# Filling the first attention head's operand stacks during the projection, on one Trainium2 core

## The chip, the cores and the metric

The kernel runs as one program on one core of a Trainium2 chip. A core has a matrix engine (TensorE, PE in the profile), a vector engine (DVE), a scalar engine (ACT), GpSimd (POOL) and SyncE (SP), which here issues every DMA. The metric is the device time of one execution in microseconds, given as the median of several runs. A span is the time from the first to the last instruction of the one execution that was profiled.

## The reference: one transformer block

The input x is 4096 tokens by 256 features, all in float32. The block computes causal attention with 16 heads of width 16 and then a gated feed-forward network, each with a layer normalisation of its input and of its output and a residual sum:

```python
q = split_heads(x @ w_q + b_q, D_K)
k = split_heads(x @ w_k + b_k, D_K)
v = split_heads(x @ w_v + b_v, D_V)
scores = jnp.einsum('bhsd,bhtd->bhst', q, k) * scale
scores = jnp.where(causal, -jnp.inf, scores)
attn = jax.nn.softmax(scores, axis=-1)
out = jnp.einsum('bhst,bhtd->bhsd', attn, v)
...
x = x + _layernorm(_L0_attn_ref(_layernorm(x, axis=-1), ...), axis=-1)
x = x + _layernorm(_L0_ffn_ref(_layernorm(x, axis=-1), ...), axis=-1)
```

The feed-forward part has ternary weights with a scale for each output, a width of 1024, and four matrix layers (a gated pair, two hidden layers, an output layer).

## The kernel before: three stages in a row

Each stage is a block of five instruction streams, one for each engine, written out by hand with semaphores between them. No stream begins a stage before all five have finished the one ahead; that is the barrier at a stage's end. A loop over pairs of tiles or heads stands in each stream, with its first or last pieces written out.

**Projection (`project`).** The tokens go by in 8 tiles of 512. For each, DVE normalises (`norm`), TensorE transposes (`turn`), ACT and DVE copy the result to SBUF, and TensorE multiplies by the weights of q and k (four banks) and of v (two banks). ACT rounds each q and k bank to a high part `hi`, and DVE makes the low part `lo`; both have two buffers. DVE writes v into one staging buffer `vst`, 32 columns for each head and block of 128 tokens: 16 of values, a one (which makes the sum of the weights) and 15 zeros. In each tile SP loads the x tile two ahead, waits for the last `lo`, stores `hi` and `lo` (1 MB each) to the scratch tensor `qk_parts` in HBM, waits for v and stores `vst` to `v_rows` in HBM. DVE may write `vst` again only when that store has landed (`v_stored`), and ACT and DVE may write `hi` and `lo` again when theirs have (`qk_stored`).

**Attention (`attend`).** A head works on two stacks in SBUF, `q_stack` and `k_stack`, of 128 partitions by 4096 tokens. Each has four groups of 16 rows that hold high or low parts, so that one multiplication gives all four products of the parts; the remaining rows are zero, or one for the key stack's last group. There are two pairs of stacks, for alternate heads. POOL clears all of them at the start of the projection, in six MEMSETs (lines 199 to 202). `load_stacks` fills a pair from `qk_parts` with 8 DMAs. Head 0 is special: the columns of tiles 0 to 6 are loaded while the last projection tile is computed (line 182), and those of tile 7 come straight from `hi` and `lo` (lines 165 to 169).

Each head first needs the maximum of each row of scores ("max" units: a multiplication on TensorE, line 729, and a reduction on DVE, line 649), and then the scores again with that maximum subtracted, the exponentials on ACT, and the products with v (line 752, which takes the rows of v in SBUF, `a_v`, as weights). The maxima of the next head are made beside the scores of this one. Only those of head 0 have nothing to hide behind: the 105 units of `FIRST_UNITS` run alone at the stage's start. They are three low units, 98 units of the upper half of the queries in the order of tiles 7, 6, 5, 4, a transposition, and three more.

**Feed-forward (`feed_forward`).** It reuses the stacks for its activations and takes the last 500 us or so; the change does not touch it.

Of the kernel before, what the change touches and what calls it, by code (L numbers as in the profile page):

```python
# [26 lines left out]
P = 128  # L27
S = 4096
# [46 lines left out]
ST_CR = 1  # L75
PART_Q = (0, 0, 1, 1)
PART_K = (0, 1, 0, 1)

# [13 lines left out]
def project(nc, io, qk_d, v_d, ident, causal, stacks, qk_stored, v_stored, first_loaded):  # L92


    with ExitStack() as ctx:
# [6 lines left out]
        vst = sb("vst", [P, H, CB, Q4])  # L102
# [20 lines left out]
        CLEARS = 2 + 3 * len(stacks)  # L123
# [13 lines left out]
        with nc.Block() as block:  # L137

            @block.sync
            def _(sp):  # L140
# [17 lines left out]
                def tile(pair, u, left):  # L158
                    t = pair * 2 + u
                    if left == 2:  # L160
                        load(t + 2, u)
                    hold(sp, lo_done, t * M + M + QK_CR, passed)
                    if left == 0:

                        for quad in range(len(PART_Q)):
                            to = slice(quad * Q4, quad * Q4 + DK)
                            for st, part, m in zip(stacks[0], (PART_Q[quad], PART_K[quad]), (0, KD)):
                                sp.dma_start(st[to, S - TOK:S].bitcast(F32), (hi, lo)[part][0:DK, u, m].bitcast(F32)
                                             ).then_inc(first_loaded[1], 16)
                    for part, src in ((0, hi), (1, lo)):  # L170
                        sp.dma_start(qk_v[part, :, :, bass.ds(t * TOK, TOK)],
                                     src[:, u].bitcast(F32)).then_inc(qk_stored[u], 16)
                    hold(sp, v_done, t * VP + VP + V_CR, passed)
                    sp.dma_start(v_d[:, :, bass.ds(t * CB, CB), :].rearrange("h p c e -> p h c e"),
                                 vst[:]).then_inc(v_stored, 16)
# [8 lines left out]
                tiles_in_pairs(sp, tile)  # L184

            @block.gpsimd
            def _(pool):
                for u in range(2):
                    pool.sem_inc(qk_stored[u], 32 * ST_CR)
# [7 lines left out]
                pool.wait_ge(cleared, 2)  # L197
                chain = Chain(pool, cleared, 2)
                for q_st, k_st in stacks:
                    chain.link(pool.memset(q_st[:].bitcast(F32), 0.0))  # L200
                    chain.link(pool.memset(k_st[0:3 * Q4].bitcast(F32), 0.0))
                    chain.link(pool.memset(k_st[3 * Q4:P].bitcast(F32), 1.0))

            @block.scalar
            def _(act):
# [27 lines left out]
            def _(dve):  # L233
# [28 lines left out]
                def tile(pair, u, left):  # L262
                    t = pair * 2 + u
                    dve.wait_ge(qk_stored[u], pair * 32 + 32)
# [23 lines left out]
                dve.wait_ge(cleared, 2)  # L288
# [106 lines left out]
def side_plan():  # L395
# [7 lines left out]
            for n, unit in enumerate(rest)]  # L403
# [53 lines left out]
def attend(nc, io, qk_d, v_d, attn_d, den_d, raw_d, weights, consts, front, exact, ident, causal, stacks,  # L457
           values_sb, stored, qk_stored, v_stored, first_loaded, ps):
# [5 lines left out]
    with ExitStack() as ctx:  # L464
        sb = lambda name, shape, dt=F32: ctx.enter_context(nc.sbuf_tensor("a_" + name, shape, dt))
        sem = lambda name: ctx.enter_context(nc.semaphore("a_" + name))
        v_sb = sb("v", [P, 2, NB, Q4])
# [41 lines left out]
        with nc.Block() as block:  # L509

            @block.sync
            def _(sp):
                def load_v(h, u):
                    sp.dma_start(v_sb[:, u], v_d[bass.ds(h, 1)].rearrange("a p c e -> (a p) c e")
                                 ).then_inc(v_loaded, 16)
# [27 lines left out]
                def head(h, u):  # L543
                    if not is_last(h):
                        if is_first(h):
                            for odd in range(2):
                                sp.wait_ge(qk_stored[odd], 32 * (NT // 2 + ST_CR))
# [84 lines left out]
            def _(dve):  # L632
# [71 lines left out]

                nc.vector.memset(part_max[:], LOWEST).then_inc(part_cleared, 1)
                dve.wait_ge(part_cleared, 1)
# [14 lines left out]
            def _(pe):  # L721
# [17 lines left out]
                def values(h, u, g):  # L739
# [9 lines left out]
                    for c in range(CB):  # L749
# [3 lines left out]
                                              v_sb[:, u, kb], probs[:, (g * CB + c) % N_PROBS, c0:TOK],  # L753
# [44 lines left out]
                pe.wait_ge(part_cleared, 1)  # L798
# [452 lines left out]
def build(nc, io):  # L1251

    with ExitStack() as ctx:
        dram = lambda name, shape: nc.dram_tensor(name, shape, F32, kind="Internal").ap()
        qk_d = dram("qk_parts", [2, 2 * D, S])
        v_d = dram("v_rows", [H, P, NB, Q4])
# [13 lines left out]
        first_loaded = [sem(f"first_loaded{n}") for n in range(2)]  # L1270
        project(nc, io, qk_d, v_d, ident, causal, stacks, qk_stored, v_stored, first_loaded)
# [7 lines left out]
               values_sb, stored, qk_stored, v_stored, first_loaded, ps)  # L1279
# [46 lines left out]
```

## Time and profile before

| | |
|---|---|
| median of 3 runs | 2641.88 us (2641.06 to 2642.45) |
| the profiled execution | 2637.43 us, of which the span is 2635.7 us |
| PE busy | 2535.1 us, 96% of the span |
| DVE busy | 1927.6 us, 73% |
| ACT busy | 1406.5 us, 53% |
| POOL busy | 170.2 us, 6% |
| mean granted TensorE clock | 0.976 of 2.4 GHz |

PE is the engine of the whole span: in all but the first two and a few later fortieths its slices show nine tenths or more. The change lies in the first 200 us or so, so the page's totals say little about it. What is to be read is the timeline of that stretch: which engine waits for which, and what the 16 DMA engines move meanwhile.

### The profile page before, as it was taken

What the parts mean: (1) busy time and instruction counts of PE and PEld (TensorE: products, weight loads), DVE (VectorE), ACT (ScalarE), POOL (GpSimd) and SP (SyncE); (2) the same over time, 40 slices, a digit from 0 to 9 for tenths busy, and PEclk for the clock granted to TensorE, in tenths of its full rate; (3) what the DMA queues carried; (4) which work ended last, traced back from release to release, by engine and by line L of the source; (5) the groups of instructions that cost most, each with busy time, mean ns of one, the idle gap of its engine ahead of it and who ended that gap; (6) DMA issues with size and microseconds to landing.
All of it is one profiled execution on the core that took longest, in us unless ns stands there. A gap on an engine that the chain in (4) does not pass through costs nothing. (4 is left out here: it accounts for less than half of the span.)

```text
span 2635.7 us, 46411 instructions
## 1 busy us (share of the span) xinstructions
PE 2535.1 (96%) x12866; PEld 1542.3 (59%) x12866; DVE 1927.6 (73%) x4321; ACT 1406.5 (53%) x2729; POOL 170.2 (6%) x524
## 2 busy tenths in 40 slices
PE   6799999999999999999999999999979999999998
PEld 3445555455545555555554554555358888888887
DVE  7598887788878878878887887877554766566554
ACT  1206666666666666666666666666742333323331
POOL 3000100101001010010100101001000000000000
PEclk9959999999999999999999999999989999999999
DMA  5977303023030230312303113030010000010000
GB/s 180 264 233 230 47 3 46 12 36 46 1 47 11 36 46 1 46 19 29 46 1 47 19 28 46 2 46 6 17 28 25 33 9 27 31 33 31 11 1 17
DMA packets 60990, 120.85 MB, mean 46 GB/s; under 512 B 10000, under 2 KB 41232, under 8 KB 57872
## 3 DMA queue, kind: packets, MB, share of 16 engines
q1 hardware_dynamic: 60736, 117.72, 21.1%
q8 instruction: 128, 2.10, 0.4%
q14 instruction: 126, 1.03, 0.2%
HBM read 83.09 MB, written 45.35 MB: 49 GB/s over the span
## 5 line engine op out<-in xcount | busy, mean ns | idle before, releaser
L649 DVE TENSOR_REDUCE a_part_max<-ps 128x1 f32<-128x512 f32 (+3 forms) x2176 | 1279.2, 638 | 325.0 <-PE ps L729 320.7
L616 ACT ACTIVATE a_probs<-ps 128x512 f32<-128x512 f32 (+3 forms) x2304 | 1124.0, 565 | 662.4 <-PE ps L771 662.0
L771 PE MATMUL ps<-q_stack,k_stack 128*128 128x512 f32 (+3 forms) x2304 | 929.0, 413 | 28.0 <-issue 19.5
L729 PE MATMUL ps<-k_stack,q_stack 112*128 112x512 f32 (+3 forms) x2304 | 869.9, 401 | 21.1 <-DMA k_stack<-qk_parts 18.4
L771 PEld LDWEIGHTS ps<-q_stack,k_stack 128*128 128x128 f32 x2304 | 431.3, 190 | 584.4 <-ACT a_probs L616 492.5
L752 PE MATMUL ps<-a_probs,a_v 128*32 128x512 f32 (+3 forms) x4608 | 592.7, 569 | 0.0
L729 PEld LDWEIGHTS ps<-k_stack,q_stack 112*128 112x128 f32 x2304 | 448.7, 196 | 132.8 <-DVE a_part_max L649 28.4
L1152 PE MATMUL ps<-q_stack,ffn_h 128*128 128x512 f32 x1024 | 400.7, 391 | 0.0
L1152 PE MATMUL ps<-k_stack,ffn_h 128*128 128x512 f32 x1024 | 398.7, 389 | 0.0
L593 POOL TENSOR_SCALAR_AFFINE_SELECT a_probs<-a_probs 128x128 f32<-128x128 f32 x512 | 147.8, 294 | 1756.7 <-ACT a_probs L616 1753.8
L1152 PEld LDWEIGHTS ps<-q_stack,ffn_h 128*128 128x128 f32 x1024 | 192.2, 188 | 40.0
L1152 PEld LDWEIGHTS ps<-k_stack,ffn_h 128*128 128x128 f32 x1024 | 192.2, 188 | 40.0
L972 ACT ACTIVATE f_ring<-ps,ffn_h_s 128x512 f32<-128x512 f32 x128 | 85.2, 688 | 216.6 <-PE ps L1152 216.3
L752 PEld LDWEIGHTS ps<-a_probs,a_v 128*32 128x32 f32 x4608 | 90.7, 108 | 170.8 <-issue 83.4
L1062 DVE CAST q_stack<-f_ring 128x512 fp32r<-128x512 f32 x128 | 54.3, 424 | 162.1 <-ACT f_ring L972 162.1
L654 DVE CUSTOM_DVE_ANT_0 ps<-ps,causal 128x128 f32<-128x128 f32 x512 | 142.9, 300 | 0.0
L1093 DVE SCALAR_TENSOR_TENSOR f_ring<-ps,ffn_w_s,f_ring 128x512 f32<-128x512 f32 x64 | 47.5, 750 | 90.1 <-ACT f_ring L992 53.1
L1152 PE MATMUL ps<-f_xh,ffn_w 128*128 128x512 f32 x256 | 102.1, 399 | 2.1 <-DVE f_xl L1058 2.1
L1152 PE MATMUL ps<-f_xl,ffn_w 128*128 128x512 f32 x256 | 101.8, 398 | 0.0
L1063 DVE TENSOR_TENSOR k_stack<-f_ring,q_stack 128x512 fp32r<-128x512 f32 x128 | 88.6, 692 | 4.4
L654 DVE DVE_READ_ACCUMULATOR2_ANT a_part_max<- 128x1 f32 x512 | 72.6, 142 | 0.0
L992 ACT ACTIVATE f_ring<-ps,ffn_w_s 128x512 f32<-128x512 f32 x64 | 43.5, 689 | 39.9 <-PE ps L1152 39.8
(83 smaller groups left out, 1126.4 us busy)
## 6 DMA issues: line engine op xcount, KB each, us to landing
q_stack<-qk_parts SPq DMA_DIRECT2D x60, 256.0 KB, 10.4
k_stack<-qk_parts SPq DMA_DIRECT2D x60, 256.0 KB, 12.1
qk_parts<-p_hi SPq DMA_DIRECT2D x8, 1024.0 KB, 4.2
qk_parts<-p_lo SPq DMA_DIRECT2D x8, 1024.0 KB, 6.6
v_rows<-p_vst SPq DMA_DIRECT2D x8, 1024.0 KB, 7.8
a_v<-v_rows SPq DMA_DIRECT2D x16, 512.0 KB, 17.4
ffn_h<-raw_h SPq DMA_DIRECT2D x2, 4096.0 KB, 22.2
p_xin<-in_x SPq DMA_DIRECT2D x8, 512.0 KB, 8.2
```

Of the source, the lines that this page charges most:

```text
L593: nc.gpsimd.affine_select(out=cols, in_=cols, compare_op=ALU.is_ge, fill=0.0, base=0, pattern=[[1, P]], channel_multiplier=-1).then_inc(ma ...
L616: nc.scalar.activation(probs[:, n % N_PROBS, c0:TOK], ps[:, PSUM_SCORES + n % N_SCORES, c0:TOK], ACT.Exp, scale=SCALE).then_inc(probs_made, 1)
L649: last = nc.vector.tensor_reduce(part_max[:, sb_, t0 // TOK:t0 // TOK + 1], ps[:, bank, col:col + w - on], AX.X, ALU.max)
L654: last = nc.vector.tensor_tensor_reduce(out=block_, in0=block_, in1=causal[:], scale=1.0, scalar=LOWEST, op0=ALU.add, op1=ALU.max, accum_o ...
L729: mm = nc.tensor.matmul(ps[:, bank, col:col + w], q_st[0:K_MAX, sb_ * P:(sb_ + 1) * P], k_st[0:K_MAX, t0:t0 + w], start=True, stop=True)
L752: mm = nc.tensor.matmul(ps[c * Q4:(c + 1) * Q4, PSUM_OUT + half, c0:TOK], v_sb[:, u, kb], probs[:, (g * CB + c) % N_PROBS, c0:TOK], start= ...
L771: nc.tensor.matmul(ps[:, PSUM_SCORES + n % N_SCORES, c0:TOK], k_st[:, kb * P:(kb + 1) * P], q_st[:, j * TOK + c0:(j + 1) * TOK], start=Tru ...
L972: nc.scalar.activation(ring[:, (FB + n) % N_RING], ps[:, BF + m % NF], ACT.Gelu, scale=scales[:, m:m + 1]).then_inc(gelu_done, 1)
L1062: chain.link(nc.vector.tensor_copy(dst_h, src))
L1063: nc.vector.tensor_tensor(dst_l, src, dst_h.bitcast(F32), ALU.subtract).then_inc(split_done, 1)
L1093: nc.vector.scalar_tensor_tensor(out=ring[:, m % N_RING], in0=ps[:, BF + (2 * m + 1) % NF], scalar=s2[:, m:m + 1], in1=ring[:, m % N_RING] ...
L1152: mm = nc.tensor.matmul(ps[:, bank], as_(w[:, k, m * P:(m + 1) * P]), as_(part[:, k]), start=(k == 0 and part is hi), stop=(k == w[:].shap ...
```

## The change

It does five things. (1) After each projection tile, 8 small DMAs of 16 rows by 512 columns copy that tile's part of head 0 from `hi` and `lo` into head 0's stacks, before the tile is stored to `qk_parts`; the 8 loads of tiles 0 to 6 from HBM are gone, and with them their semaphores. (2) The stacks are cleared in 48 pieces of 512 columns, head 0's first, in place of 6 of 4096 columns. (3) A row of v is 17 columns wide, in `vst`, `v_rows` and `a_v`: the 15 zeros are gone. TensorE still takes 32 columns as weights and so reads into the next row; those results are not stored. The very last 15 columns are cleared by a new small MEMSET on DVE. (4) Head 0's 98 first maxima go in the order of tiles 4, 5, 6, 7, and TensorE waits for tile 7's DMAs only at unit 70 of 105. (5) SP's loop over tiles is written out.

```diff
 ST_CR = 1
+VW = DK + 1
+TILE_STORES = 16 * (2 + 2 * len(PART_Q))
+def tile_kept(t):
+    return (t % 2, TILE_STORES * (t // 2 + 1 + ST_CR))
...
-        vst = sb("vst", [P, H, CB, Q4])
+        vst = sb("vst", [P, H, CB, VW])
...
-                def tile(pair, u, left):
-                    t = pair * 2 + u
-                    if left == 2:
+                def tile(t):
+                    u = t % 2
+                    if t + 2 < NT:
                         load(t + 2, u)
                     hold(sp, lo_done, t * M + M + QK_CR, passed)
-                    if left == 0:
-                        for quad in range(len(PART_Q)):
-                            to = slice(quad * Q4, quad * Q4 + DK)
-                            for st, part, m in zip(stacks[0], (PART_Q[quad], PART_K[quad]), (0, KD)):
-                                sp.dma_start(st[to, S - TOK:S].bitcast(F32), (hi, lo)[part][0:DK, u, m].bitcast(F32)
-                                             ).then_inc(first_loaded[1], 16)
+                    if t == 0 or t == NT - 1:
+                        sp.wait_ge(cleared, CLEARS + (3 * NT if t else 0))
+                    for quad in range(len(PART_Q)):
+                        to = slice(quad * Q4, quad * Q4 + DK)
+                        for st, part, m in zip(stacks[0], (PART_Q[quad], PART_K[quad]), (0, KD)):
+                            sp.dma_start(st[to, t * TOK:(t + 1) * TOK].bitcast(F32),
+                                         (hi, lo)[part][0:DK, u, m].bitcast(F32)).then_inc(qk_stored[u], 16)
...
-                    if left == 1:
-                        sp.wait_ge(cleared, CLEARS)
-                        for odd in range(2):
-                            sp.wait_ge(qk_stored[odd], 32 * (NT // 2 + ST_CR - odd))
-                        load_stacks(sp, qk_d, 0, stacks[0], slice(0, S - TOK), first_loaded[0])
...
-                pool.memset(vst[:, :, :, DK + 1:Q4], 0.0).then_inc(cleared, 1)
-                pool.memset(vst[:, :, :, DK:DK + 1], 1.0).then_inc(cleared, 1)
+                pool.memset(vst[:, :, :, DK:VW], 1.0).then_inc(cleared, 1)
...
+                    for t in range(NT):
+                        cols = slice(t * TOK, (t + 1) * TOK)
+                        chain.link(pool.memset(q_st[:, cols].bitcast(F32), 0.0))
+                        chain.link(pool.memset(k_st[0:3 * Q4, cols].bitcast(F32), 0.0))
+                        chain.link(pool.memset(k_st[3 * Q4:P, cols].bitcast(F32), 1.0))
...
-                    act.wait_ge(qk_stored[u], pair * 32 + 32)
+                    act.wait_ge(qk_stored[u], pair * TILE_STORES + TILE_STORES)
...
-FIRST_UNITS = ([("max", 0, u) for u in max_units(1)[:HEAD_START // 2]] + [("max", 0, u) for u in max_units(0)]
+FIRST_UNITS = ([("max", 0, u) for u in max_units(1)[:HEAD_START // 2]]
+               + [("max", 0, u) for u in sorted(max_units(0), key=last_tile)]
+N_EARLY = sum(unit[0] == "max" and last_tile(unit[2]) < NT - 1 for unit in FIRST_UNITS[:-1 - HEAD_START // 2])
...
-        v_sb = sb("v", [P, 2, NB, Q4])
+        v_sb = sb("v", [P, 2, NB * VW + Q4 - VW])
...
+                nc.vector.memset(v_sb[:, :, NB * VW:], 0.0).then_inc(part_cleared, 1)
...
-                                              v_sb[:, u, kb], probs[:, (g * CB + c) % N_PROBS, c0:TOK],
+                                              v_sb[:, u, kb * VW:kb * VW + Q4], probs[:, (g * CB + c) % N_PROBS, c0:TOK],
...
-                pe.wait_ge(first_loaded[0], 16 * LOADS)
+                for t in (NT - 3, NT - 2):
+                    odd, count = tile_kept(t)
+                    pe.wait_ge(qk_stored[odd], count)
                 for n, unit in enumerate(FIRST_UNITS):
-                    if n == HEAD_START // 2:
-                        pe.wait_ge(first_loaded[1], 16 * LOADS)
+                    if n == N_EARLY:
+                        odd, count = tile_kept(NT - 1)
+                        pe.wait_ge(qk_stored[odd], count)
```

How the instructions stand, at three places. On POOL, at the program's start, before (`p_vst` is the staging buffer of v):

```order
L192 MEMSET p_vst 128x64x15
L193 MEMSET p_vst 128x64
L200 MEMSET q_stack 128x4096
L201 MEMSET k_stack 96x4096
L202 MEMSET k_stack 32x4096
L200 MEMSET q_stack 128x4096
```

and there now:

```order
L194 MEMSET p_vst 128x64
L203 MEMSET q_stack 128x512
L204 MEMSET k_stack 96x512
L205 MEMSET k_stack 32x512
L203 MEMSET q_stack 128x512
L204 MEMSET k_stack 96x512
```

The clearing is the same area in pieces of an eighth, and one MEMSET of v is gone. On SP, one tile in the middle of the projection, before (`p_hi` and `p_lo` are the two parts, `qk_parts` and `v_rows` lie in HBM):

```order
L155 ISA [waits p_normed]
L155 DMA p_xin<-in_x 128x4x256
L61 ISA
L171 ISA [waits p_lo_done]
L171 DMA qk_parts<-p_hi 128x4x512
L171 ISA
L171 DMA qk_parts<-p_lo 128x4x512
L61 ISA
L174 ISA [waits p_v_done]
L174 DMA v_rows<-p_vst 128x16x128
```

and there now:

```order
L162 DMA p_xin<-in_x 128x4x256 [waits p_normed]
L176 DMA q_stack<-p_hi 16x512 [waits p_lo_done]
L176 DMA k_stack<-p_hi 16x512
L176 DMA q_stack<-p_hi 16x512
L176 DMA k_stack<-p_lo 16x512
L176 DMA q_stack<-p_lo 16x512
L176 DMA k_stack<-p_hi 16x512
L176 DMA q_stack<-p_lo 16x512
L176 DMA k_stack<-p_lo 16x512
L179 DMA qk_parts<-p_hi 128x4x512
L179 DMA qk_parts<-p_lo 128x4x512
L182 DMA v_rows<-p_vst 128x16x68 [waits p_v_done]
```

Eight DMAs now stand ahead of the tile's stores, and v's store is narrower. On TensorE, at the start of the attention stage, before (`first_loaded0` counts the loads of tiles 0 to 6):

```order
L319 MATMUL p_ps<-p_wv,p_xT 128x256 x3
L137 UNCONDITIONAL_BRANCH
L720 UNCONDITIONAL_BRANCH [waits barrier_Pool_Activation_PE_DVE_SP_release]
L729 MATMUL ps<-k_stack,q_stack 128x512 [waits first_loaded0,a_part_cleared]
L729 MATMUL ps<-k_stack,q_stack 128x512 x2
```

and there now:

```order
L325 MATMUL p_ps<-p_wv,p_xT 128x256 x3
L144 UNCONDITIONAL_BRANCH
L735 UNCONDITIONAL_BRANCH [waits barrier_Pool_Activation_PE_DVE_SP_release]
L744 MATMUL ps<-k_stack,q_stack 128x512 [waits qk_stored0,qk_stored1,a_part_cleared]
L744 MATMUL ps<-k_stack,q_stack 128x512 x2
```

The first unit now waits for the stores and copies of tiles 5 and 6 in place of the eight loads.

## Rows read from the trace of the kernel before

**Rows 1.** The page: busy tenths of the 16 DMA engines, in 40 slices of 66 us.

```profile
DMA  5977303023030230312303113030010000010000
```

**Rows 2.** Timeline of the start: start us, us, engine, line, operation, count, [idle before].

```profile
1.90 0.20 POOL L193 MEMSET p_vst<- 128x64 f32 x1
2.16 3.51 POOL L200 MEMSET q_stack<- 128x4096 f32 x1
...
5.37 0.43 SPq L151 DMA_DIRECT2D causal<-in_causal  x1
...
6.75 2.51 DVE L248 TENSOR_SCALAR p_var<-p_mv 128x4 f32<-128x4 f32 x1
...
9.75 13.99 DVE L254 TENSOR_SCALAR p_xn<-p_xin,p_mv,p_rstd 128x256 f32<-128x256 f32 x4
...
23.89 1.94 PE L298 MATMUL p_ps<-ident,p_xn 128*128 128x128 f32 x8 [23.89 <-DVE p_xn L254]
```

**Rows 3.** Windows: from:to, length, busy us by engine, PEclk, DMA share, GB/s.

```profile
59.80:71.00 11.20, 11.20 (x42) 6.91 (x41) 8.36 (x24) 3.34 (x6) 0.00 (x0) 1.00 1.01 325
61.50:65.00 3.50, 3.50 (x12) 1.96 (x11) 2.42 (x10) 0.00 (x0) 0.00 (x0) 1.00 1.03 378
67.00:68.60 1.60, 1.60 (x5) 0.71 (x4) 1.60 (x4) 0.69 (x1) 0.00 (x0) 1.00 1.04 290
26.00:27.00 1.00, 0.19 (x1) 0.20 (x2) 1.00 (x3) 0.46 (x1) 0.00 (x0) 1.00 1.04 370
```

**Rows 4.** Timeline of SP's DMA issues in the projection.

```profile
37.41 0.41 SPq L171 DMA_DIRECT2D qk_parts<-p_hi  x1
...
41.02 0.37 SPq L174 DMA_DIRECT2D v_rows<-p_vst  x1
...
64.05 3.60 SPq L155 DMA_DIRECT2D p_xin<-in_x  x1
...
116.58 0.63 SPq L168 DMA_DIRECT2D q_stack<-p_hi  x1
...
123.36 0.37 SPq L174 DMA_DIRECT2D v_rows<-p_vst  x1
```

**Rows 5.** Timeline of TensorE and DVE between the stages.

```profile
113.88 3.62 PE L319 MATMUL p_ps<-p_wv,p_xT 128*128 128x256 f32 x16
132.90 1.62 PE L729 MATMUL ps<-k_stack,q_stack 112*128 112x512 f32 x3 [15.40 <-DMA k_stack<-qk_parts]
...
124.27 0.30 DVE L705 MEMSET a_part_max<- 128x288 f32 x1 [5.98 <-PEq L137]
133.77 1.89 DVE L649 TENSOR_REDUCE a_part_max<-ps 128x1 f32<-128x512 f32 x3 [9.20 <-PE ps L729]
135.98 17.30 DVE L649 TENSOR_REDUCE a_part_max<-ps 128x1 f32<-128x512 f32 x29 [0.32 <-PE ps L729]
```

**Rows 6.** DMA issues, first 200 us: out<-in, count, KB each, us to landing.

```profile
v_rows<-p_vst SPq DMA_DIRECT2D x8, 1024.0 KB, 7.8
...
causal<-in_causal SPq DMA_DIRECT2D x1, 32.0 KB, 4.3
```

**Rows 7.** DMA packets from 129.4 to 132.4 us, mostly copies of 16 rows.

```profile
DMA packets 222, 0.23 MB, mean 77 GB/s; under 512 B 110, under 2 KB 110, under 8 KB 222
...
q1 hardware_dynamic: 222, 0.23, 72.2%
```

**Rows 8.** Timeline of DVE: last `lo` of tiles 0 and 7, tile 7's v copies.

```profile
36.43 0.75 DVE L267 SCALAR_TENSOR_TENSOR p_lo<-p_ps,p_bqk,p_hi 128x512 fp32r<-128x512 f32 x1 [0.96 <-ACT p_hi L219]
...
114.80 0.75 DVE L267 SCALAR_TENSOR_TENSOR p_lo<-p_ps,p_bqk,p_hi 128x512 fp32r<-128x512 f32 x1 [0.97 <-ACT p_hi L219]
116.17 0.76 DVE L276 TENSOR_TENSOR p_vst<-p_ps,p_bv 128x256 f32<-128x256 f32 x2 [0.62 <-DMA v_rows<-p_vst]
117.53 0.76 DVE L276 TENSOR_TENSOR p_vst<-p_ps,p_bv 128x256 f32<-128x256 f32 x2 [0.60 <-PE p_ps L319]
```

**Rows 9.** The page, groups: TensorE's loads of v as weights.

```profile
L752 PEld LDWEIGHTS ps<-a_probs,a_v 128*32 128x32 f32 x4608 | 90.7, 108 | 170.8 <-issue 83.4
```

More of the change, by code:

```diff
@@ L175, in tile @@
                                  vst[:]).then_inc(v_stored, 16)
[L176 to L184 removed]
+                for t in range(NT):
+                    tile(t)
             @block.gpsimd
@@ L188, in _, with clear @@
                 for u in range(2):
-                    pool.sem_inc(qk_stored[u], 32 * ST_CR)
+                    pool.sem_inc(qk_stored[u], TILE_STORES * ST_CR)
                 pool.sem_inc(v_stored, 16 * ST_CR)
-                pool.memset(vst[:, :, :, DK + 1:Q4], 0.0).then_inc(cleared, 1)
-                pool.memset(vst[:, :, :, DK:DK + 1], 1.0).then_inc(cleared, 1)
[L197 to L202, printed above, removed]
+                pool.memset(vst[:, :, :, DK:VW], 1.0).then_inc(cleared, 1)
+                pool.wait_ge(cleared, 1)
+                chain = Chain(pool, cleared, 1)
+                def clear(stack):
+                    q_st, k_st = stack
+                    for t in range(NT):
+                        cols = slice(t * TOK, (t + 1) * TOK)
+                        chain.link(pool.memset(q_st[:, cols].bitcast(F32), 0.0))
+                        chain.link(pool.memset(k_st[0:3 * Q4, cols].bitcast(F32), 0.0))
+                        chain.link(pool.memset(k_st[3 * Q4:P, cols].bitcast(F32), 1.0))
+                clear(stacks[0])
+                clear(stacks[1])
             @block.scalar
@@ L414, with last_tile @@
 assert NU % N_SIDE == 0 and TILES % N_PROBS == 0 and TILES % N_SCORES == 0
-FIRST_UNITS = ([("max", 0, u) for u in max_units(1)[:HEAD_START // 2]] + [("max", 0, u) for u in max_units(0)]
+def last_tile(unit):
+    return max(piece[0] for piece in unit) // CB
+FIRST_UNITS = ([("max", 0, u) for u in max_units(1)[:HEAD_START // 2]]
+               + [("max", 0, u) for u in sorted(max_units(0), key=last_tile)]
                + [("turn", 0, 0)] + [("max", 0, u) for u in max_units(1)[HEAD_START // 2:HEAD_START]])
+N_EARLY = sum(unit[0] == "max" and last_tile(unit[2]) < NT - 1 for unit in FIRST_UNITS[:-1 - HEAD_START // 2])
 assert len(FIRST_UNITS) % N_SIDE == 0
@@ L457, in attend @@
 def attend(nc, io, qk_d, v_d, attn_d, den_d, raw_d, weights, consts, front, exact, ident, causal, stacks,
-           values_sb, stored, qk_stored, v_stored, first_loaded, ps):
+           values_sb, stored, qk_stored, v_stored, ps):
     with ExitStack() as ctx:
@@ L545, in head @@
                         if is_first(h):
-                            for odd in range(2):
-                                sp.wait_ge(qk_stored[odd], 32 * (NT // 2 + ST_CR))
+                            for t in (NT - 2, NT - 1):
+                                odd, count = tile_kept(t)
+                                sp.wait_ge(qk_stored[odd], count)
                         else:
@@ L1255, in build @@
         qk_d = dram("qk_parts", [2, 2 * D, S])
-        v_d = dram("v_rows", [H, P, NB, Q4])
+        v_d = dram("v_rows", [H, P, NB, VW])
         attn_d = dram("attn_rows", [D, S])
@@ L1269, in build @@
         qk_stored, v_stored = [sem(f"qk_stored{u}") for u in range(2)], sem("v_stored")
-        first_loaded = [sem(f"first_loaded{n}") for n in range(2)]
-        project(nc, io, qk_d, v_d, ident, causal, stacks, qk_stored, v_stored, first_loaded)
+        project(nc, io, qk_d, v_d, ident, causal, stacks, qk_stored, v_stored)
         ps = ctx.enter_context(nc.psum_tensor("ps", [P, 8, TOK], F32))
```

21 lines of the change are left out of this document (11 added, 10 removed).

## The prediction

> **What bounds the kernel now.** TensorE is busy for 96% of the span, and once head 0's first maxima are done it hardly idles again. Whatever brings that point forward comes off the time whole. I read the views in the order in which the first 200 us run, since nothing later has an instruction added or moved.
>
> The slices of DMA time come first [rows 1]: the engines are full only in the second slice, 66 to 132 us. So there, and nowhere else, a DMA more or less can cost time.
>
> The timeline of the start shows the first loss [rows 2]. DVE's small TENSOR_SCALAR of `p_var` lasts 2.51 us and the four of `p_xn` 13.99 us together, 3.5 us each, which is the 3.51 us of one POOL MEMSET: one DVE operation gets through at the end of each MEMSET. TensorE begins at 23.89 us, released by `p_xn`.
>
> In the steady tile both TensorE and the DMA engines are full: 11.20 us busy of 11.20, and a DMA share of 1.01 [rows 3]. Landing times do not grow from tile to tile, so TensorE sets the 11.2 us, but the DMA engines have nothing left. SP shows it too: its x load lasts 3.60 us as an issue, held up behind the v store [rows 4].
>
> Last, the gap between the stages [rows 5]: TensorE ends the projection at 117.50 us and starts the first unit at 132.90, held by a load of `k_stack`. The barrier was open earlier, since DVE's MEMSET of the new stage ran at 124.27. From then on DVE goes without pause, some 0.6 us a unit; its 17.30 us row of 29 reductions starts at 135.98.
>
> **The change part by part.** Numbers are of the profiled execution (2637.43 us: span 2635.7 and 1.7 around it); the median of the runs lies 4.45 us above it, and I move my result by that.
>
> *Clearing in pieces.* A MEMSET of 64 columns takes 0.20 us and one of 4096 takes 3.51 [rows 2], so 512 columns take some 0.57. `p_var` then waits at most 0.57 and ends near 7.4 us, not 9.26; the square root and reciprocal take the 0.49 us that lie between 9.26 and 9.75, so `p_xn` starts near 7.9 and needs 4 x 0.57 = 2.3 us. TensorE starts at 10.4 in place of 23.89: 13.5 us earlier. That is allowed by the weights: the last load was issued at 5.37 + 0.43 [rows 2] and took 4.3 [rows 6], so all is there at 10.1, and the first projection comes 2.9 us after the first transposition. The 48 pieces last until some 30 us; tile 1's `p_xn`, at most one piece each, has a whole tile of slack. If DVE gained nothing the price is the 13.5; if no operation waited at all, 1.5 us more would be won.
>
> *Eight small DMAs in each tile.* At the end of the last tile such issues take SP 0.59 to 0.63 us [rows 4], so 4.7 us come ahead of each tile's stores. SP had 3.6 us of blocked issue and waits in its tile, so its own time just fits. What the DMA engines pay: between 129.4 and 132.4 us they moved 112 packets of 2 KB of this kind and 110 tiny ones in 72.2% of 16 x 3.0 us [rows 7], 34.7 us, so at most 0.31 us a packet. I take 0.28; the lower bound is 0.09, an ordinary 2 KB packet (16 x 2048 bytes at 378 GB/s, rows 3). Eight packets on each engine: 2.2 us a tile.
>
> *Value rows of 17.* A v store is 2048 packets, 128 on each engine, of 512 bytes before and 272 now. The old price: the tile's 1.01 x 11.2 = 11.3 us, less q and k (2.10 MB at 378 GB/s, share 1.03: 5.7 us) and x (0.52 MB at 370, share 1.04: 1.5 us), leaves 4.1 us, 32 ns a packet [rows 3]. In its clean stretch a 512 byte packet costs 16 x 512 / 290 x 1.04 = 29 ns and a 2 KB one 89, so a line through both gives 20 ns at 272 bytes, and with the same 32/29 some 22. The trace has no write of under 512 bytes, so the bounds are 15 ns (by bytes) and, from the row of 512, 32 ns; a dearer one is a rival below. I take 22, 2.8 us a tile.
>
> Here a rule speaks against the change. The Trainium skill, "DMA: Bandwidth & Descriptors", Specifications, names 512 bytes as the smallest transfer at full rate and says that below it the DMA engine reads, modifies and writes. By the line the sum stands as below; by the rule, taken as twice the 32 ns, it would turn into a loss, and this is the third rival. No row here shows which holds.
>
> *The new tile.* 5.7 + 1.5 + 2.8 + 2.2 = 12.2 us of DMA time, over 1.01: 12.1 us against TensorE's 11.2. So the DMA engines become the bound of the projection, and v's landing is what comes late: DVE waits for `v_stored` before it copies v, and the next normalisation and `lo` stand behind that on DVE. It waited so once before, 0.62 us in tile 7 [rows 8].
>
> *The path to the first unit.* Tile 0's last `lo` ended at 37.18 [rows 8] and now ends at 23.7. SP issues its q and k stores 0.23 + 4.7 us later, at 28.6 (before: 37.41 [rows 4]). The v store of tile 0 landed at 41.02 + 7.8 = 48.8 [rows 4, 6], 1.6 us after 37.41 + 5.7 + 4.1; so now at 28.6 + 5.7 + 2.8 + 1.6 = 38.7. Six more tiles at 12.1, less one x load (five stand between, not six): tile 6's v store lands at 109.8. DVE then copies tile 7's v, 2.1 us (116.17 to 118.29, rows 8), SP issues its last store by 112.4, and the barrier and the MEMSETs take 1.0 us (123.73 to 124.57 before, and a second small one): first unit at 113.4. The first reduction follows 0.87 us later and three take 1.8 us, so the fourth starts at 116.1 where it was 135.98 [rows 5]. The sum is 19.9 us. Without the DMA bound SP's last issue would come 7.2 us after tile 7's last `lo` (102.05), at 109.4: the most to be won is 22.9.
>
> *The rest, at nothing.* TensorE's new wait at the first unit is for tiles 5 and 6, whose stores stand ahead of tile 6's v in the queue, so it ends before the barrier; behind it are all the units. The wait at unit 70 comes 42 us (70 x 0.6) after the start, when tile 7's DMAs have landed for 30 us; the order by tile serves that alone and moves no count. ACT's and DVE's wait for ten DMAs in place of two rests on the same landings, some 6 us ahead of need. The weights' 15 columns are hidden or not by the matter of the fourth rival.
>
> **The rivals.**
>
> *A 272 byte packet costs what a 512 byte one does* (for it: most of a small packet may be fixed cost; against it: 29 ns to 89 ns between 512 bytes and 2 KB is nearly by bytes). 10 ns x 128 x 7 tiles = 9 us less: 10.9 won, 2631 us.
>
> *The clearing still holds DVE* (POOL's next piece takes its turn first each time; against it: one DVE operation came through at every boundary). Then only 19.9 - 13.5 = 6.4 us are won: 2635.5. The Trainium skill, "SBUF — State Buffer", Who interferes with whom, gives the shared port to whichever instruction starts first, for the whole instruction; by that a wait ends with one piece, and I give this rival little.
>
> *Short writes are dear.* Each v store waits on itself, DVE behind it, and the projection behind DVE. Each nanosecond above 22 costs 0.9 us, so the point of no change is 22 + 19.9/0.9 = 44 ns, 1.4 times the old packet. A short write that first reads what it overwrites moves its bytes twice; at twice the old price, 64 ns, 42 ns x 0.9 = 37.6 us go, 17.7 more than is won: 2660, slower than before. For it: nothing so small is written in this trace; against: the line.
>
> *Loads of v at steps of 68 bytes are slower.* 4608 loads at 108 ns [rows 9]; they hide under matmuls now, and 4.3 ns each, exposed, would undo the gain. At the 190 ns of a full load, all exposed, 378 us would be lost; at nothing, none. Nothing speaks for it but the odd step.
>
> **How the numbers follow.** Forecast, packet 15 to 27 ns: 0.50, 2641.88 - 19.9 = 2622 us, own range 2618 to 2627. Packet as before (27 to 38 ns): 0.22. Clearing still holds: 0.05. Packet 38 to 50 ns, about no change: 0.08; above, slower: 0.11. Loads of v slower: 0.04. Faster by over 0.2% (5.3 us, about what a measurement here tells from none) has 0.50 + 0.22 + 0.05 = 0.77, within 0.08, slower 0.15. The range of 2617 to 2643 goes from the most that can be won, and a little, to packets of some 47 ns; it leaves out the dear writes and slow loads.
>
> **What would show it.** TensorE's first transposition near 10.4 us and `p_xn` at some 2.3 us. Tiles 12.1 us apart, with DVE idle for `v_rows` in nearly each. The v store landing later than 7.8 us after its issue. The first unit near 113 us, right behind the barrier, and no wait at unit 70. The stretch after head 0's maxima as long as before. Wrong it is if tiles stay at 11.2 us, if they pass 13, or if the head loop changes its length.

## The result, and the profile after

The changed kernel takes 2630.23 us (median of 6 runs, 2628.88 to 2633.44), the kernel before in the same comparison 2641.47 (6 runs, 2639.61 to 2642.94). The ratio is 0.9959, 95% interval 0.9947 to 0.9972: 11.2 us faster, where 19.9 were forecast. The profiled executions lie closer together, 2632.21 us (2.0 above that median) against 2637.43 (4.0 below), so gains below are counted by ratios and mechanisms are read from traces. The profiled pair alone is only 5.2 us apart.

The start went as forecast. Timeline of the changed kernel's start, which answers to [rows 2] (start us, us, engine, line, operation):

```profile
1.33 0.53 POOL L203 MEMSET q_stack<- 128x512 f32 x1
...
6.79 0.32 DVE L254 TENSOR_SCALAR p_var<-p_mv 128x4 f32<-128x4 f32 x1
...
7.59 2.62 DVE L260 TENSOR_SCALAR p_xn<-p_xin,p_mv,p_rstd 128x256 f32<-128x256 f32 x4
...
10.36 1.94 PE L304 MATMUL p_ps<-ident,p_xn 128*128 128x128 f32 x8 [10.36 <-DVE p_xn L260]
```

A piece of clearing lasts 0.53 us and each `p_xn` 0.65, so VectorE now waits for one piece at a time, and TensorE starts 13.5 us earlier than at 23.89. The Trainium skill, "SBUF — State Buffer", Who interferes with whom, says of a VectorE operation that uses the ports shared with GpSimd that whichever of the two issues first keeps them for its whole instruction. The trace agrees, before (3.50 us for each `p_xn` beside MEMSETs of 3.51) and after.

The end of the projection shows the loss. First the start of head 0's scores on TensorE, in the kernel before and in the changed one; then VectorE and TensorE between the stages, answering to [rows 5]:

```profile
200.76 0.80 PE L771 MATMUL ps<-q_stack,k_stack 128*128 128x512 f32 x1 [1.32 <-DMA q_stack<-a_neg_rows]
...
193.55 0.80 PE L786 MATMUL ps<-q_stack,k_stack 128*128 128x512 f32 x1 [1.31 <-DMA q_stack<-a_neg_rows]
```

```profile
121.76 1.42 DVE L282 TENSOR_TENSOR p_vst<-p_ps,p_bv 128x256 f32<-128x256 f32 x4 [4.46 <-DMA v_rows<-p_vst]
125.63 0.08 DVE L719 MEMSET a_v<- 128x30 f32 x1 [2.46 <-PEq L144]
125.73 0.30 DVE L720 MEMSET a_part_max<- 128x288 f32 x1
```

```profile
126.08 9.61 PE L744 MATMUL ps<-k_stack,q_stack 112*128 112x512 f32 x16 [6.84 <-DVE a_part_max L720]
```

The first unit starts at 126.08 us: 6.8 us before the old 132.90, and 12.7 behind the forecast 113.4. It stands right behind the barrier and the two MEMSETs, as forecast; but tile 6's v store, which frees the staging buffer for tile 7's values, lands at 121.76 where 109.8 was worked out. The scores of head 0 begin at 193.55, 7.2 us earlier than before, and from there to the end both take about as long (2436.9 us, 2434.9 before).

Between the two lie the tiles. VectorE's waits from 20 to 135 us, and SyncE's timeline of one tile, answering to [rows 8] and [rows 4]:

```profile
DVE p_vst L282 <- DMA v_rows<-p_vst: 31.7, 7, 5.9
```

```profile
58.44 5.61 SPq L162 DMA_DIRECT2D p_xin<-in_x  x1
64.15 0.57 SPq L176 DMA_DIRECT2D q_stack<-p_hi  x1
...
68.56 0.59 SPq L176 DMA_DIRECT2D k_stack<-p_lo  x1
69.20 0.58 SPq L179 DMA_DIRECT2D qk_parts<-p_hi  x1
69.82 0.51 SPq L179 DMA_DIRECT2D qk_parts<-p_lo  x1
70.47 1.00 SPq L182 DMA_DIRECT2D v_rows<-p_vst  x1
71.60 5.64 SPq L162 DMA_DIRECT2D p_xin<-in_x  x1
```

VectorE waits for `v_rows` in seven tiles, 31.7 us in all. SyncE does not wait at all in this tile: its issues follow each other without a gap for 71.60 - 58.44 = 13.16 us. The eight copies take 5.0, the three stores 2.4, and the x load 5.6, since it is held up behind the v store: 3.60 us before [rows 4], 5.61 now. From one landing of v to the next it is 13.0 to 13.5 us, not 12.1.

Windows, columns as in [rows 3]: the round that ends where these lines begin their copies, SyncE's first copies, and the stretch from the next tile's last copy to its stores.

```profile
51.04:64.15 13.11, 11.22 (x41) 6.66 (x40) 8.17 (x23) 3.12 (x6) 0.00 (x0) 1.00 0.99 262
...
64.15:66.00 1.85, 1.85 (x9) 1.37 (x8) 0.00 (x0) 0.00 (x0) 0.00 (x0) 1.00 1.22 153
82.00:84.00 2.00, 2.00 (x6) 0.84 (x5) 2.00 (x7) 0.00 (x0) 0.00 (x0) 1.00 0.40 87
```

A share of 0.99 over the tile looks like DMA engines that are simply full. The two short windows say otherwise: for a while the packets' times add up to 1.22 of the engines' time while only 153 GB/s move, and then the engines stand more than half empty, at 0.40. TensorE does its 11.2 us in 13.1.

The short writes are cheap. From 63.0 to 64.1 us only packets of v moved; the DMA view of that window:

```profile
DMA packets 937, 0.25 MB, mean 232 GB/s; under 512 B 937, under 2 KB 937, under 8 KB 937
...
q1 hardware_dynamic: 937, 0.25, 97.6%
```

16 x 1100 ns x 0.976 / 937 is 18.3 ns for a 272-byte packet, against 29 for one of 512 bytes in its clean stretch [rows 3] and 89 for one of 2 KB; a straight line through those two gives 20. The Trainium skill, "DMA: Bandwidth & Descriptors", Specifications, has a transfer below 512 bytes read, modified and written; the trace shows no price for it: the packet below that size costs a little less than the line gives, not more. The measurement decides.

And the loads of v as weights are as before [rows 9]:

```profile
L767 PEld LDWEIGHTS ps<-a_probs,a_v 128*32 128x32 f32 x4608 | 91.1, 108 | 171.1 <-issue 86.7
```

### The profile page after: what moved, and what is told of

Same layout as the page of the kernel before. It is cut to its first block and busy times, and to the rows that moved or that the text cites. A ratio compares the mean times of both kernels' runs of the same rounds, so it can differ in the third digit from the quotient of the medians.

```text
span 2630.5 us, 46430 instructions
## 1 busy us (share of the span) xinstructions
PE 2540.9 (97%) x12866; PEld 1544.0 (59%) x12866; DVE 1914.4 (73%) x4322; ACT 1405.3 (53%) x2729; POOL 173.6 (7%) x565
## 5 line engine op out<-in xcount | busy, mean ns | idle before, releaser
L744 PE MATMUL ps<-k_stack,q_stack 112*128 112x512 f32 (+3 forms) x2304 | 869.8, 401 | 10.5 <-DVE a_part_max L720 6.8
```

The source lines that it names most:

```text
L744: mm = nc.tensor.matmul(ps[:, bank, col:col + w], q_st[0:K_MAX, sb_ * P:(sb_ + 1) * P], k_st[0:K_MAX, t0:t0 + w], start=True, stop=True)
```

## The experiments

Theory A: SyncE's queue, in which the eight copies stand ahead of the stores, sets the tile. Theory B: the transfers themselves take 13 us. Theory C: the single staging buffer for v closes the loop. Each run was compared with runs of the kernel before on the same chip. "First unit" is the start of head 0's first multiplication in the profiled execution.

| Kernel | Median us | Ratio to before, 95% interval | First unit |
|---|---|---|---|
| changed kernel | 2630.23 | 0.9959 [0.9947, 0.9972] | 126.08 |
| stores ahead of copies | 2622.74 | 0.9931 [0.9917, 0.9944] | 117.12 |
| no copies | 2611.29 | 0.9893 [0.9877, 0.9908] | 106.36 |
| rows 32 wide | 2635.28 | 0.9982 [0.9973, 0.9991] | 130.25 |
| six large clears | 2641.30 | 1.0003 [0.9994, 1.0012] | 137.03 |
| two v buffers | 2629.73 | 0.9967 [0.9955, 0.9978] | 124.39 |
| stores first, x early, two v | 2623.30 | 0.9942 [0.9929, 0.9956] | 117.72 |
| copies issued by ACT | 2664.78 | 1.0108 [1.0092, 1.0123] | 139.83 |
| before, with small clears | 2625.48 | 0.9955 [0.9941, 0.9969] | 119.98 |
| copies made by GpSimd | 2615.79 | 0.9911 [0.9896, 0.9926] | 108.24 |
| order undone | 2631.14 | 0.9968 [0.9956, 0.9981] | 124.79 |
| x three ahead | 2627.47 | 0.9955 [0.9941, 0.9969] | 124.03 |
| x three ahead, two v | 2628.44 | 0.9957 [0.9943, 0.9970] | 125.56 |

The gains follow the first unit to within some 4 us, with one exception (ACT's, below). So the question is mainly what moves that start; differences of a few microseconds between medians decide nothing.

### Stores ahead of the copies

```diff
+for part, src in ((0, hi), (1, lo)): ...   # q and k stores
 for quad in range(len(PART_Q)): ...        # eight copies
-for part, src in ((0, hi), (1, lo)): ...
```

> In each tile SP issues the two stores of q and k ahead of the eight small copies, in place of behind them; nothing else differs from the changed kernel. Theory A (SP's order: the tile takes 13.2 us because the eight copies take SP 5 us to issue, begin only when the x load behind the v store has been accepted, and leave the DMA engines half empty meanwhile): the engines now move q and k while the copies are issued, the tile falls to between 11.2 and 12.1 us, TensorE's waits for p_xn (1.6 to 2.2 us a tile) mostly go, the first unit of maxima comes 7 to 13 us earlier than the 126.1 us of the changed kernel, and the time falls by as much: 2617 to 2624. Theory B (DMA work: the tile is as long as the DMA engines need for its packets, in whatever order): the tile stays at 13.1 to 13.3 us and the time at 2630 within 3 us.

Measured 0.9931, its interval clear of the changed kernel's: 0.0028 x 2641, some 7 us more won. SyncE's timeline and a window of one tile:

```profile
84.65 1.64 SPq L179 DMA_DIRECT2D q_stack<-p_hi  x1
86.33 1.21 SPq L179 DMA_DIRECT2D k_stack<-p_hi  x1
```

```profile
53.30:65.40 12.10, 11.42 (x41) 6.83 (x40) 8.03 (x24) 3.12 (x6) 0.00 (x0) 1.00 1.00 289
```

The same transfers now fit in a tile of 12.1 us, at 289 GB/s in place of 262 (283 and 286 in neighbouring tiles): theory B falls as it stood. The first four copies' issues are held up instead (1.1 to 1.7 us each where one takes 0.59), but the stores issued just ahead of them move meanwhile (397 GB/s from 74.5 to 80.5 us).

### No copies

The eight copies are left out, so head 0's stacks stay as cleared.

> The eight small copies of each tile are left out, so head 0's stacks hold no q and k and its result is not computed; every wait and every other DMA stays. Theory A: SP's chain is 5 us a tile shorter, TensorE sets the tile at 11.2 us, the first unit comes some 17 us earlier (near 109 us, 7 tiles by 2.0 us and the last tile's 5 us of issue less what overlaps), time 2611 to 2618. Theory B, with copies at 0.15 to 0.28 us a packet and so 1.2 to 2.2 us of DMA work a tile: the tile falls by that to 11.2 to 12.0 us, first unit 6 to 13 us earlier plus the last tile's 5 us, time 2613 to 2622. A theory that short rows of v hold the projection back: tile stays near 13 us, only the last tile's 5 us are won, time 2625.

TensorE does tiles of 11.2 us, and the first unit waits 2.19 us only:

```profile
106.36 0.98 PE L739 MATMUL ps<-k_stack,q_stack 112*128 112x512 f32 x3 [2.19 <-DMA qk_parts<-p_hi]
```

By the ratios the copies cost (0.9959 - 0.9893) x 2641 = 17 us where they stand, and 10 behind the stores. The forecast allowed 7 x 0.9 us of longer tiles and 4.7 us of issue ahead of the last stores, 11 us. That is close to the 10 of the other order, in which, though, no copy stands ahead of the last stores of q and k; so the agreement proves little.

### Two buffers for v

```diff
-vst = sb("vst", [P, H, CB, VW])
+vst = sb("vst", [P, 2, H, CB, VW])
```

with a semaphore for each buffer.

> The changed kernel with two staging buffers of v in place of one, so that DVE waits for the v store of two tiles ago; SP's order as in the changed kernel. Theory A (SP is the bound: its issues fill the whole 13.2 us of a tile, copies 5.0, stores 2.3, the x load held up 5.6): DVE's waits of 4.5 us for v_rows go, SP stays as busy as it was, the tile stays at 13.0 to 13.2 us, first unit within 2 us of 126, time 2627 to 2631. Theory C (the one buffer closes the loop: v lands, DVE copies, normalises, makes lo, SP stores): the tile falls to 12.1 us or less, first unit 7 us or more earlier, time 2623 or less.

0.9967: no gain. VectorE's waits for `v_rows` are gone, and in their place it now waits for x (20 to 135 us), 18.1 us in all where it was 31.7:

```profile
DVE p_stats L249 <- DMA p_xin<-in_x: 18.1, 5, 5.7
```

Theory C falls as the sole cause.

### The x load three tiles ahead

```diff
-if t + 2 < NT: load(t + 2, u)
+if t == 0: load(2, 0)
 hold(sp, lo_done, t * M + M + QK_CR, passed)
+if t + 3 < NT: load(t + 3, 1 - u)
```

> The load of x is issued three tiles ahead, right behind the wait for lo and so ahead of the copies, and no longer behind the store of the values; the copies stay ahead of the stores of q and k. Theory A: SyncE's block of 5.6 us at the x load goes, and what is left of its chain in a tile (copies 5.0, three stores 2.1, x load 0.6 to 2, waits) lets the tile be 12.1 to 12.5 us; first unit 117 to 120, 2621 to 2626. If not the x load's place but the copies ahead of the stores set the tile (the stores and v still come late, and VectorE waits for v_rows as before), the time stays at 2628 to 2631.

SyncE's timeline and VectorE's waits:

```profile
69.46 0.57 SPq L181 DMA_DIRECT2D qk_parts<-p_hi  x1
...
70.70 1.02 SPq L184 DMA_DIRECT2D v_rows<-p_vst  x1
76.72 0.76 SPq L162 DMA_DIRECT2D p_xin<-in_x  x1
77.53 0.61 SPq L178 DMA_DIRECT2D q_stack<-p_hi  x1
```

```profile
DVE p_vst L284 <- DMA v_rows<-p_vst: 34.7, 7, 7.1
```

The block of 5.6 us is gone and SyncE is idle from 71.7 to 76.7, waiting for `lo`. The time is that of the changed kernel (0.9955 against 0.9959), and VectorE waits for v no less than before. So SyncE's busy time is not what sets the tile; theory A in that form missed.

### Both: x three ahead and two v buffers

> Both earlier edits in one kernel: the value rows alternate between two buffers, and the load of x goes three tiles ahead, behind the wait for lo. The copies stay ahead of the stores of q and k. Each edit alone left the tile at 13 us: with two value buffers VectorE waited for x, with the early x load it waited for the value store. Theory A, sharpened: two loops pass through SyncE's queue behind the eight copies (value store to value buffer, x load to x buffer), both some 13.2 us long, and each hides the other; with both cut nothing waits for the order of SyncE, transfers may pile up, the DMA engines are never short of work, and the tile falls to what their work takes, 12.1 us, as in the two runs with stores first; TensorE reaches the end of the projection at 104 to 112, first unit 116 to 119, 2621 to 2624 us. Rival D: it is the copies themselves, in whatever order, that leave the DMA engines at part of their rate while they are issued; then tiles stay at 13 on SyncE, the first unit comes at 122 to 126 and the time is 2627 to 2630 us.

A miss again: 2628.44 us, the time that the rival had (its cause, the copies "in whatever order", is not borne out by the runs with the stores first). Hardly any engine waits for the v buffer or for x now. TensorE does tiles of 11.2 us until 90 us, and then ACT waits for a buffer of `hi`, 18.0 us in three places (waits of all engines, 20 to 130 us):

```profile
ACT p_hi L228 <- DMA qk_parts<-p_lo: 18.0, 3, 9.6
```

SyncE lags behind, and what it is held up by has moved on to the next issue in the queue, where there is no x load left to be first:

```profile
98.56 1.02 SPq L184 DMA_DIRECT2D v_rows<-p_vst  x1
99.69 5.70 SPq L178 DMA_DIRECT2D q_stack<-p_hi  x1
105.44 0.58 SPq L178 DMA_DIRECT2D k_stack<-p_hi  x1
```

From the v store at 71.36 to that at 123.58 are four tiles, 13.1 us each on average. Here, too, the issue behind the v store is held for some 5.6 us, x load or copy.

### Stores first, x early and two v buffers

The same two edits, with the stores ahead of the copies.

> Three edits together: q and k stores ahead of the copies, the x load ahead of both (three tiles ahead, since its buffer is free then), two staging buffers of v. Theory A: nothing on SP stands behind the v store any more, and DVE does not wait for it; the tile falls below the 12.1 us of the run with the stores first, to the DMA engines' own work of 11.3 to 11.9 us; first unit at 111 to 115 us, time 2614 to 2620. If DMA work were 12.2 us as the prediction summed it, or if the port-limited copies held the queue: the tile stays at 12.0 to 12.2 us, first unit at 116 to 118, time 2621 to 2624.

2623.30 us, no better than the order of the stores alone. TensorE ends the projection at 103.9 us and then waits, since SyncE's rounds take 12.1 us (v stores issued at 70.21 and 82.31):

```profile
117.72 1.65 PE L748 MATMUL ps<-k_stack,q_stack 112*128 112x512 f32 x3 [13.80 <-DVE a_part_max L724]
```

Read together, these runs separate cleanly. With the copies ahead of the stores, whether the waits are uncut, either one cut, or both, it is 13.0 to 13.5 us from v store to v store in rounds with an x load (one round of 14.3 to 14.7 in three of the four kernels) and 12.5 to 13.2 in those without. With the stores ahead, the waits cut or not, it is 12.0 to 12.4 and 11.3. The waits of VectorE, ACT and SyncE show who is late; the order in the queue decides by how much.

One length runs through the traces and accounts for the 13.1. It goes from the issue of a tile's first store (`qk_parts<-p_hi`) to the end of SyncE's first issue behind that tile's v store. In the six kernels with the copies ahead and rows of 17 it is 7.98 to 8.08 us in 37 of 42 rounds and longer in the other five, whatever that issue is and however early SyncE comes to it: 8.04 for the x load of the changed kernel (69.20 to 77.24), and 8.02 with x three ahead (69.46 to 77.48), where SyncE came to it only at 76.72. The copies stand behind it and take another 5.0 up to the next tile's first store, and 8.0 + 5.0, with the small gaps between issues, is the round. So the queue sets the tile through what it holds up, not through the time that SyncE is busy, and the 5 us in which SyncE stood idle there freed nothing. In the kernel before the length is 7.9 us, from this store to the end of the x load at 64.05 + 3.60 [rows 4], with no copies behind it:

```profile
59.80 0.38 SPq L171 DMA_DIRECT2D qk_parts<-p_hi  x1
```

With the stores ahead, the copies are issued inside this length. What ends the hold is not shown. In the changed kernel's tile the second of the two stores had landed by then, 6.7 us after its issue at 69.82, while v landed only at 81.85.

Two things stay open. The windows of the changed kernel (1.22 at 153 GB/s, and 0.40) do not explain the extra 1.0 us, since the run with the stores first has such stretches too: a share of 1.20 at 170 GB/s from 71.5 to 72.5 us, and 0.64 at 134 GB/s from 81.5 to 82.5. And what sets the 12.1 us with the stores first was not tested. The forecast gave the same size for the transfers (theory B), but its terms did not come out one by one: v's packets cost 18.3 ns and not 22, so 2.3 us a tile and not 2.8, and a round without an x load is 0.8 us shorter, not 1.5.

### The parts of the change

*Six large clears*, each stack cleared in one MEMSET for each region again:

```diff
-for t in range(NT):
-    cols = slice(t * TOK, (t + 1) * TOK)
+for t in range(1):
+    cols = slice(0, S)
...
```

> The stacks are cleared in six MEMSETs of 4096 columns again, all else as in the changed kernel. If DVE's early operations each wait for one MEMSET, p_var and p_xn take 2.5 and 14 us again, TensorE begins some 13 us later at 23 to 24 us, and since SP's chain sets the tiles from the first one on, nothing of it is caught up: first unit 12 to 13.5 us later, time 2642 to 2644. If the loss at the start were caught up in the DMA-bound tiles (TensorE waits there anyway): 2630 to 2634.

```profile
23.06 1.94 PE L304 MATMUL p_ps<-ident,p_xn 128*128 128x128 f32 x8 [23.06 <-DVE p_xn L260]
```

Ratio 1.0003: the pieces are worth (1.0003 - 0.9959) x 2641 = 11.6 us, as much as the whole change wins.

*The kernel before, with small clears alone*:

> The kernel before with one edit, the clearing in 48 pieces. Theory: the whole start is won and nothing takes it back, since that kernel's tiles are bound by TensorE at 11.2 us: transposition at 10.4 to 11.0 us (the v MEMSET of 0.9 us stays), first unit 12.5 to 13.5 us earlier, near 120 us, time 2626 to 2629 against 2640. Rival: the DMA engines, already full, cannot follow earlier: less than 8 us won.

0.9955: clearing in pieces wins alone what the change wins whole. In the trace TensorE is through with the projection by 104.6 us and waits for the loads of the stacks as it always did:

```profile
119.98 1.62 PE L731 MATMUL ps<-k_stack,q_stack 112*128 112x512 f32 x3 [15.39 <-DMA k_stack<-qk_parts]
```

So filling the stacks tile by tile, with narrow rows and the new order together, brings nothing that the times can tell from zero: it takes this wait away and gives it back as longer tiles. By the traces it even costs some 6 us, since the first unit stands at 119.98 here and at 126.08 in the changed kernel.

*Rows 32 wide*, so `VW` is 32 again:

> Rows of v are 32 columns wide again (the 15 added columns hold ones and are not used); all else as in the changed kernel. Both theories A and B: a v store is 128 packets of 512 bytes on each engine at 28 to 32 ns in place of 272 bytes at 18 to 22, 1.2 to 1.5 us more between q and k and the x load; the tile goes from 13.2 to 14.4 to 14.7 us, first unit 8 to 11 us later, time 2638 to 2642. If a short packet cost as much as a long one, or if the x load did not wait for the v store: no change, 2630. Either way the head loop of 2000 us tells whether weights at steps of 68 bytes cost anything: by both theories nothing, under 2 us.

0.9982: the narrow rows win (0.9982 - 0.9959) x 2641 = 6 us, less than the 8 to 11 expected. The sign settles the rival of dear short writes.

*The order undone*:

```diff
-sorted(max_units(0), key=last_tile)
+max_units(0)
```

and the wait for tile 7 back in its old place.

> Only the order is put back: the first maxima of head 0 in their old order, with the wait for the last tile at the old place; filling, clears and narrow rows stay as in the changed kernel. In the changed kernel the seventh tile's copies were down long before TensorE came to unit 70 and no unit waited there. Theory: what the order by tile buys is the time from the end of the last tile's copies to the last store and the barrier, of which the first unit waits only for the barrier anyway; the loss is 2 to 7 us, 2632 to 2637. Rival: the order is worth nothing because the barrier after the last v store releases everything at once, 2629 to 2631.

The ratio is 0.9968 against 0.9959, with intervals that overlap. The trace shows a price of 2.50 us, as one of the first units waits for tile 7:

```profile
128.93 8.35 PE L744 MATMUL ps<-k_stack,q_stack 112*128 112x512 f32 x14 [2.50 <-DMA qk_parts<-p_lo]
```

The order is worth about that, by the trace; by the times it can't be told from nothing.

### The copies made elsewhere

*Issued by ACT* in place of SyncE:

> The eight copies of each tile are issued by ACT, after its last work of the tile and when lo is done; SP keeps the changed kernel's other issues in their order. Theory A: SP is back to the 11.2 us tile of the kernel before (it has no copies to issue), the copies run beside the stores, ACT has room for 5 us of issue beside 3.4 us of work; tile 11.2 to 12.1 us as the DMA work allows, first unit at 107 to 115 us, time 2612 to 2620. If it is the copies' own transfer that costs (Theory B), the tile stays near 13 us and the time near 2630. A price of its own: if an issue from ACT is held up as SP's are, ACT's hi comes late and the tile goes above 12.5 us.

A miss, and slower than before. ACT's timeline:

```profile
73.45 1.52 ACTq L230 DMA_DIRECT2D q_stack<-p_lo  x1
75.33 1.84 ACTq L230 DMA_DIRECT2D k_stack<-p_hi  x1
...
79.87 0.20 ACT L209 ACTIVATE p_std<-p_var 128x4 f32<-128x4 f32 x1 [10.53 <-issue]
```

A held-up issue holds the engine: ACT stands 10.5 us before its next square root, and tiles take 15 us. Scores of head 0 start at 207.81, 7.1 us later than before the change. From there to the end this kernel takes 20.3 us more than the kernel before. TensorE's waits for ACT's `a_probs`, 17.0 us against 5.8, are 11.2 of these; the mean granted clock was 0.969 against 0.976. Why is not settled.

*Made by GpSimd* as instructions, with a semaphore of their own:

```diff
-sp.dma_start(st[to, cols], (hi, lo)[part][0:DK, u, m]).then_inc(qk_stored[u], 16)
+pool.tensor_copy(st[to, cols], (hi, lo)[part][0:DK, u, m]).then_inc(copied, 1)
```

> The eight copies of a tile are made by GpSimd as instructions (16 rows x 512 elements, SBUF to SBUF) instead of by SyncE's DMAs; all else as in the changed kernel. Neither a DMA issue nor a DMA packet is spent on them. Theory A (SyncE's in-order issue sets the tile): tiles come back to 11.2 us as in the run without copies, and the first unit of head 0 starts near that run's 106.4 us, at 106 to 109; 2611 to 2616 us. Rival: GpSimd's instructions and VectorE's hold each other up, as the long clears did with the normalising before the change (13.99 us in place of 2.6). With eight copies of 0.5 to 1.1 us (the clear of 128 x 512 took 0.55) that is at most 4 to 9 us a tile in which p_xn, lo or the value copies on VectorE stand: tiles of 13 us and more, first unit after 120, 2625 us or later.

2615.79 us, the fastest version that computes everything: 24.6 us faster than the kernel before, 13 more than the change. GpSimd's and TensorE's timelines:

```profile
68.98 0.60 POOL L212 CAST q_stack<-p_hi 16x512 fp32r<-16x512 f32 x1 [6.37 <-DVE p_lo L280]
69.54 0.60 POOL L212 CAST k_stack<-p_hi 16x512 fp32r<-16x512 f32 x1
```

```profile
100.83 3.62 PE L332 MATMUL p_ps<-p_wv,p_xT 128*128 128x256 f32 x16
108.24 0.97 PE L751 MATMUL ps<-k_stack,q_stack 112*128 112x512 f32 x3 [3.79 <-DVE a_part_max L727]
```

Tiles are 11.2 us, the first unit comes 1.9 us behind the run without copies. GpSimd waits for `lo` between its rounds, so there is room. Nor does it hold VectorE up (VectorE's copies of `p_xT`, which run beside GpSimd's, groups of 36 to 104 us):

```profile
L272 DVE COPY p_xT<-p_ps 128x512 f32<-128x512 f32 x6 | 4.1, 679 | 0.0
```

They took 680 ns without any copies. The operations that stood behind the clears, `p_xn`, start after GpSimd's round is over (75.30 against 73.8).

## Why the prediction was right and wrong

The direction was right, and 2630.2 lies in the range of 2617 to 2643; but the gain was 11.2 us, not 19.9. By the prediction's own mark it is wrong: "if they pass 13", and the tiles do. The step that failed is the tile, 13.1 us where 12.1 were worked out, and behind it the sentence that SyncE's own time just fits. That the time nearly meets the 2631 us of the first rival is luck: that rival had the short packet at the price of the long one, and it cost 18.3 ns against 29. Nor does the size of the miss say much: the first unit is 12.7 us late in the trace, the medians fall 8.7 short of the forecast gain, and the profiled pair 14.7. Point by point:

- *Clearing in pieces: right.* 0.53 us a piece (0.57), `p_xn` 2.62 (2.3), TensorE at 10.36 (10.4). Undone, it costs 11.6 us; alone it wins about as much as the whole change.
- *Issue of the copies: right in size.* 0.59 us each, 5.0 us for eight.
- *272-byte packets: right in kind, forecast a little too dear.* 18.3 ns where 22 were taken and 20 came from the line. The rivals of an unchanged and of a dear packet fall.
- *"So its own time just fits": here it failed.* The 3.6 us of blocked issue were booked as room for the copies. A blocked issue is not spare time: its end hangs on the stores, 7.9 us after the first of them before the change and 8.0 after it. When SyncE came to the x load earlier after the stores than before, the block only grew, to 5.6. Room is what is left of the tile behind these 8.0 us: 4.1 of the forecast 12.1, where the copies need 5.0.
- *The new tile, 12.1 us: mis-sized.* It is 13.1 us with the copies first (four runs) and 12.1 with the stores first (two). The forecast took the sum of packet prices as the bound and did not follow SyncE's queue through a round. With the stores first the total agrees, its terms less so, and that it is the bound there was not shown.
- *The path to the first unit.* Tile 0's q store is issued at 29.73 (28.6) and its v store lands at 42.22 (38.7): 3.5 us late. Six tiles later it is 121.76 (109.8): 8.4 more, from landings 13.0 to 13.5 us apart. The end takes 4.3 us (3.6): 0.7. Together, before rounding, the 12.7 us by which the first unit is late.
- *At nothing: right.* No unit waits at the barrier's far side or at unit 70 for tile data; the loads of v cost 108 ns as before.

No rival named what happened: the copies' place in the queue, behind an issue that the last stores hold up and ahead of the next ones.

## What to carry to other kernels

An issue that blocks is a queue's backlog, not slack: work put ahead of it moves the backlog instead of filling a gap. Put large stores first in a queue and small copies behind them, so that the small ones are issued while the large ones move (12.1 against 13.1 us a tile here); and before moving a small on-chip copy to a DMA, see whether an engine that idles can make it as an instruction. A change with several parts deserves a run of its easiest part alone: here a loop around three MEMSETs wins as much as the whole did.

## What the runs showed of the hardware that was not expected

- An issue behind a tile's stores is held up whatever it carries: 5.6 us for an x load or for a 32 KB copy behind the v store, its end 8.0 us after the first store's issue. Of eight copies right behind the two large stores, the first four are held 1.1 to 1.7 us each.
- ACT's issues are held up too, though no store stands in its queue: six of the eight copies of a tile took 1.2 to 1.8 us each beside SyncE's stores, where one of SyncE's takes 0.59.
- Issues are slower beside copies: the v store's takes 1.0 us in the changed kernel and 0.37 in that with GpSimd's copies, as before the change.
- Writes of 272 bytes run at 232 GB/s, 18.3 ns each.
- A share of DMA time near 1 does not mean that the engines do all they can: 262 and 289 GB/s were moved at shares of 0.99 and 1.00, of the same transfers.
- GpSimd copies 16 rows of 512 elements in 0.60 us, from SBUF to SBUF, and at other partitions than it reads.
